# An early normalisation for the last prototype stage, without its dummy products

## The chip, the cores and the metric

The kernel runs on all 8 cores of one Trainium2 chip. The batch of 16 sequences is split, two sequences to a core; the cores exchange nothing. The time is that of one launch in device microseconds, taken on the slowest of the eight cores.

## What is computed

The input x is 16 x 512 x 128 in float32. Six residual steps follow each other:

```python
x = x + 0.5 * L0_ffn(layernorm(x))     # 8 experts, softmax gate with a threshold
x = x + L0_attn(layernorm(x))          # causal attention, 16 heads, latent of 32
x = x + 0.5 * L0_ffn(layernorm(x))
x = x + 0.5 * L1_ffn(layernorm(x))     # prototypes, the two nearest
x = x + L1_attn(layernorm(x))          # local windows, 16 heads mixed by w_th
x = x + 0.5 * L1_ffn(layernorm(x))     # prototypes, the two nearest
```

The step that matters here is the last one, the prototype network:

```python
d2 = x2 + p2[None, :] - 2.0 * (xf @ prototypes.T)          # 32 prototypes
w = softmax(-sqrt(max(d2, 0)) / t); topw, topi = top_k(w, 2)
out = sum over the two of  wt * (A[idx] @ (B[idx] @ xf) + bias[idx])   # rank 16
```

Here `xf` is the normalised row and `wt` the weight of one of the two nearest prototypes, made to sum to one.

## The kernel before

A core holds its two sequences b = 0, 1 in one tile `x_res` (`m.x`), each as four blocks k of 128 rows by 128 columns. Each engine has its own instruction stream, and semaphores order them against each other. Of the eight PSUM banks six (`m.main`) belong to the attention that runs at the time, and two (`m.side`) to whatever stands beside it.

The prototype network is the class `Proto`. It runs as four "uses": 0 and 1 ahead of the local attention for b = 0 and 1, then use 2 for b = 0 and use 3 (`LAST`) for b = 1. Use 2 is the third stage, use 3 the last one. A use is written as 64 ticks per engine. `Side` holds a list of ticks and hands them out between the steps of the attention at a set rate, on each engine by itself; so use 2 lies beside the local attention of b = 1 (`Local`). For use 3 nothing is left to lie beside: its ticks are written one after the other behind the end of the local attention and of use 2 (`side.start(m.after_local[1], 1)`; `side.finish()`).

One use of `Proto` goes as follows. On VectorE, ticks 0 and 1 take the partial statistics of the four blocks (`vector_partials`, L119), 2 to 4 join them to mean and variance (L127 to L144). GpSimd raises the variance to the power -1/2 (L157, tick 5). VectorE writes the normalised rows xn (L168, ticks 9 and 10). ScalarE squares them and sums (L541, ticks 11 and 12), with `squares_out`, a part of `hwT`, as the place for the squares themselves; TensorE transposes xn (L177, tick 12) and ScalarE copies the result to `xnT` (L182). TensorE makes the products with the prototypes (L620 and L623, tick 16), ScalarE the squared distances `d2` (L551). VectorE finds the two smallest (L457 to L499) and makes the weights w, the last of it L523. Meanwhile TensorE makes the "down" products with B (L588), in the last use all four at once into banks of `m.main`. Then come the transpose of w (L630) and its copy (L559), the weighting of the down products on VectorE (L472), their transposes (L601) and copies (L563), the bias product (L642) and the "up" products (L607) into `side[0]`, and the addition to x (L531, tick 63). The sequence is stored when its addition is done (L2185).

Before the change use 3 waits at its tick 0 on VectorE for the addition of use 2. TensorE waits for it too, at tick 12, and then issues 15 dummy products of the identity with itself (`keep_warm`, L50, `WARM_NORM`) ahead of the transposes of xn. Another 15 (`WARM`) stand ahead of the transpose of w. A float32 product appears in the trace as two MATMUL instructions, a transpose as one.

The local attention adds its output to x block by block: `add` in `Local.vector` (L1796), four times for each b.

## Time and profile before

| | us |
|---|---|
| median of 2 timed runs | 478.31 (477.85 and 478.78) |
| the profiled execution | 478.9 |
| its span on the slowest core | 477.3 |
| spans of all cores | 467.6 to 477.3 |
| TensorE busy, share of the span | 81% |
| VectorE, ScalarE, GpSimd busy | 48%, 52%, 34% |

The span runs from the first to the last instruction of the kernel on one core. Times in the rows below are microseconds from the start of the span of the core that they are taken from. A row of the timeline merges neighbouring instructions of one kind; its second number is the time from the first's start to the last's end, and what stands in brackets is the engine's idle time ahead of it and who ended it. PEclk is the share of 2.4 GHz that TensorE was granted: 1.00 is 2.4 GHz, 0.50 is 1.2 GHz.

### The profile page before, as it was taken

Reading aid. Unit: us, or ns where it says so; the run is one execution under the profiler, and the core shown is the slowest. Engines: PE = TensorE matmul, PEld = TensorE weight load, DVE = VectorE, ACT = ScalarE, POOL = GpSimd, SP = SyncE. Lnnn points to the kernel's source line nnn. Section 1 sums busy time; section 2 is a strip of 40 time slices with the busy share of each in tenths; the row PEclk is TensorE's granted clock in tenths of the full one; section 3 lists DMA queues with packets and bytes.
Section 4 is the critical chain, followed back from the end, with each engine's and each line's share of the span. In section 5 each row is a group of like instructions: output and inputs, shape, how many; then the busy total and the mean of one; then the engine's idle time right before and its main releaser. Section 6 shows DMA issues by size and latency. Waiting matters only on the chain. (4 is left out here: it accounts for less than half of the span.)

```text
span 477.3 us, 11452 instructions; the slowest of 8 cores (467.6 to 477.3 us)
## 1 busy us (share of the span) xinstructions
PE 388.8 (81%) x3719; PEld 290.6 (61%) x3719; DVE 229.6 (48%) x650; ACT 245.8 (52%) x884; POOL 161.7 (34%) x228
## 2 busy tenths in 40 slices
PE   4995569979978987995776199949889999889896
PEld 3972355647756666654565076537667887767765
DVE  2215547555654567565662544546254335443341
ACT  1233547876856777685821125644166547653112
POOL 5114005685636374567620101432031112320010
PEclk9799668999998998899999579967989999889979
DMA  6640012303252542110000000000000000000000
GB/s 159 154 127 1 1 35 55 76 15 88 67 142 75 165 120 60 46 44 2 1 1 1 0 1 2 3 1 1 1 3 1 2 1 4 1 3 1 24 0 23
DMA packets 20521, 18.02 MB, mean 38 GB/s; under 512 B 7536, under 2 KB 15536, under 8 KB 20208
## 3 DMA queue, kind: packets, MB, share of 16 engines
q1 hardware_dynamic: 17584, 13.10, 10.8%
q10 hardware_dynamic: 2880, 4.19, 3.0%
q8 instruction: 32, 0.52, 0.5%
q14 instruction: 25, 0.20, 0.1%
HBM read 7.32 MB, written 2.62 MB: 21 GB/s over the span
## 5 line engine op out<-in xcount | busy, mean ns | idle before, releaser
L1412 POOL TENSOR_TENSOR latent_p<-latent_p,latent_rinv 128x512 f32<-128x512 f32 (+1 forms) x96 | 83.6, 899 | 77.5 <-DVE latent_rinv L1280 77.3
L1355 ACT ACTIVATE latent_p<-bank,latent_nmax 128x128 f32<-128x128 f32 (+3 forms) x128 | 67.3, 538 | 23.5 <-DVE latent_nmax L1275 22.2
L1275 DVE TENSOR_REDUCE latent_nmax<-bank 128x1 f32<-128x384 f32 (+3 forms) x88 | 55.3, 637 | 34.6 <-PE bank L1489 34.4
L1487 PE MATMUL bank<-latent_stack,q_stack 128*128 128x128 f32 (+3 forms) x128 | 50.2, 440 | 9.8 <-DVE lat L1259 6.0
L1499 PE MATMUL bank<-ident,latent_p 128*128 128x128 f32 x320 | 46.0, 284 | 12.0 <-POOL latent_p L1412 5.3
L1867 ACT ACTIVATE local_p<-bank,local_nmax 128x65 f32<-128x65 f32 x128 | 38.9, 325 | 21.5 <-DVE local_nmax L1772 21.5
L1729 POOL TENSOR_TENSOR local_p<-local_p,local_rinv 128x256 f32<-128x256 f32 x32 | 19.7, 617 | 86.9 <-DVE local_rinv L1777 86.9
L1499 PEld LDWEIGHTS bank<-ident,latent_p 128*128 128x128 f32 x320 | 36.5, 146 | 17.3 <-issue 17.1
L1363 ACT COPY latent_pT<-bank 128x512 f32<-128x512 f32 x56 | 31.9, 591 | 19.0 <-PE bank L1499 18.7
L1487 PEld LDWEIGHTS bank<-latent_stack,q_stack 128*128 128x128 f32 x128 | 26.3, 208 | 19.7 <-issue 19.4
L363 PE MATMUL bank<-expert_w,moe_xnT 128*128 128x512 f32 x64 | 34.4, 626 | 1.9 <-DVE x_res L228 1.3
L2015 PE MATMUL bank<-M,local_zT 128*128 128x128 f32 x256 | 30.2, 276 | 0.0
L1489 PE MATMUL bank<-causal,identb 128*128 128x128 bf16 x128 | 30.0, 240 | 0.0
L228 DVE SCALAR_TENSOR_TENSOR x_res<-bank,moe_w,x_res 128x128 f32<-128x128 f32 x64 | 22.2, 347 | 15.4 <-PE bank L363 11.0
L2015 PEld LDWEIGHTS bank<-M,local_zT 128*128 128x128 f32 x256 | 29.6, 194 | 0.0
L1512 PE MATMUL bank<-latent_pT,lat 128*32 128x128 f32 x640 | 25.0, 284 | 5.7 <-ACT latent_pT L1363 3.8
L50 PE MATMUL bank<-ident 128*128 128x128 f32 x164 | 25.3, 311 | 4.6 <-POOL ident L750 2.8
L1998 PE MATMUL bank<-local_pT,xwin 64*128 64x512 f32 (+1 forms) x64 | 21.6, 579 | 7.7 <-ACT local_pT L1702 7.7
L1867 ACT ACTIVATION_READ_ACCUMULATOR local_p<-bank,local_nmax 128x1 f32 x128 | 27.5, 215 | 0.0
L50 PEld LDWEIGHTS bank<-ident 128*128 128x128 f32 x164 | 23.5, 222 | 6.5 <-issue 6.3
L1355 ACT ACTIVATION_READ_ACCUMULATOR latent_p<-bank,latent_nmax 128x1 f32 x128 | 27.1, 211 | 0.0
L305 ACT ACTIVATE moe_part<-bank,moe_w 128x128 f32<-128x128 f32 x64 | 19.0, 374 | 13.5 <-PE bank L363 12.8
(233 smaller groups left out, 753.8 us busy)
## 6 DMA issues: line engine op xcount, KB each, us to landing
q_stack<-q_high SPq DMA_DIRECT2D x56, 64.0 KB, 2.0
q_stack<-q_low SPq DMA_DIRECT2D x56, 64.0 KB, 2.0
Wqk<-in_L_attn_w_qkv SPq DMA_DIRECT2D x2, 512.0 KB
products_per_g<-fold_buf ACTq DMA_DIRECT2D x1, 1024.0 KB, 6.6
rows_per_h<-products_per_g ACTq DMA_DIRECT2D x1, 1024.0 KB, 6.1
products_per_h<-fold_buf ACTq DMA_DIRECT2D x1, 1024.0 KB, 4.4
x_res<-in_L_attn_x_bld SPq DMA_DIRECT2D x2, 256.0 KB, 3.8
expert_w<-in_L_ffn_expert_w SPq DMA_DIRECT2D x1, 512.0 KB, 7.7
```

The costliest lines, as they stand in the source:

```text
L50: nc.tensor.matmul(bank[:, 0:P], m.ident[:, :], m.ident[:, :], start=True, stop=True)
L363: nc.tensor.matmul(m.side[half], self.xnT[:, k * P:(k + 1) * P], m.expert_w[:, half * L:(half + 1) * L], start=True, stop=True).then_inc(s ...
L1275: nc.vector.tensor_reduce(self.nmax[:, u % 2, j0:j1], self.scored(u, beat), AX.X, ALU.max, negate=True).then_inc(self.mx.sem, 1)
L1355: nc.scalar.activation(self.p[:, u % self.PBUFS, j, 0:n], self.scored(u, beat)[:, j - j0, :], ACT.Exp, bias=self.nmax[:, u % 2, j:j + 1], ...
L1363: nc.scalar.copy(self.pT[:, u % 2, k, :], self.bank(job)).then_inc(self.back[False].sem, 1)
L1412: last = nc.gpsimd.tensor_tensor(pu, pu, bc(self.rinv[:, u % 4, j:j + 2], 2, end - start), ALU.mult)
L1487: nc.tensor.matmul(bank[:, j - j0, :], self.qS[:, (b * NG + g) % 2, j, qb * P:(qb + 1) * P], self.latS[:, b, 0:(qb + 1) * P], start=True, ...
L1489: last = nc.tensor.matmul(bank[:, j - j0, qb * P:(qb + 1) * P], m.identb[:, :], m.causal[:, :], start=False, stop=True, skip_group_check=True)
L1499: last = nc.tensor.transpose(bank[:, j * P:(j + 1) * P], self.p[:, u % self.PBUFS, j, k * P:(k + 1) * P], m.ident[:, :])
L1512: last = nc.tensor.matmul(bank[j * LD:(j + 1) * LD, 0:P], self.lat[:, b, k, :], self.pT[:, u % 2, k, j * P:(j + 1) * P], start=(k == 0), s ...
L1867: last = nc.scalar.activation(self.p[:, v % self.PBUFS, g, u % 2 * KW:(u % 2 + 1) * KW], self.scored(u)[:, g, :], ACT.Exp, bias=self.nmax[ ...
L2015: last = nc.tensor.matmul(bank[:, 0:D], self.zT[:, h, k * P:(k + 1) * P], m.M1[:, h, :], start=False, stop=(h == H - 1))
```

## The change

The last use no longer waits for the addition of the third stage before it normalises. Its rows belong to b = 1, while the third stage works on b = 0, so that the two don't touch the same rows of x.

- The partial statistics of blocks 0 to 2 of b = 1 are taken within the local attention, each behind the next block's addition; that of block 3 stands at tick 0 of the last use.
- The addition of use 2 to x (`add`) moves on VectorE from the end of use 2 to behind tick 10 of use 3, that is behind the normalised rows.
- The transposes of xn go to `main[0]` in place of `side[0]`, as the third stage's sums are still in `side[0]`.
- ScalarE's squares wait for the third stage's "up" products, which read `hwT`, and TensorE's closing bias product waits for the third stage's addition, which reads `side[0]`.
- Both groups of 15 dummy products are taken out, with the wait in front of the first.

```diff
--- before.py
+++ after.py
@@ -413,7 +413,6 @@
 
     TICKS = 64
     LAST = 2 * NB - 1
-    WARM, WARM_NORM = 15, 15
     WEIGH_AT, DOWN_AT, TURN_AT, BACK_AT, UP_AT = (42, 46, 47, 59), (29, 46, 50, 57), (49, 53, 58, 61), (45, 57, 61, 63), (60, 62, 62, 62)
 
     def __init__(self, nc, sb, m):
@@ -442,6 +441,9 @@
     def down_bank(self, use, k):
         return self.m.main[k] if use == self.LAST else self.m.side[0]
 
+    def norm_bank(self, use):
+        return self.m.main[0] if use == self.LAST else self.m.side[0]
+
     def turn_bank(self, use, k):
         return self.m.main[NT + k % 2] if use == self.LAST else self.m.side[1]
 
@@ -472,15 +474,21 @@
             nc.vector.tensor_tensor(self.hw[:, k % 2], self.down_bank(use, k).rearrange("p (n r) -> p n r", r=RANK),
                                     bc(self.w[:, k, :], 2, RANK), ALU.mult).then_inc(self.hw_done.sem, 1)
 
+        def add(use, b):
+            dve.wait_ge(self.o.sem, self.o.at(use))
+            xb = m.x[:, b * NT:(b + 1) * NT, :]
+            nc.vector.tensor_tensor(xb, xb, m.side[0].rearrange("p (k o) -> p k o", o=D), ALU.add).then_inc(self.done.sem, 1)
+
         def tick(use, b, t):
             if t == 0:
-                if use:
+                if use and use != self.LAST:
 
                     dve.wait_ge(self.done.sem, self.done.at(use - 1))
                 dve.wait_ge(*m.x_for_proto[use])
-                norm.vector_partials(use, b, (0, 1))
+                norm.vector_partials(use, b, (NT - 1,) if use == self.LAST else (0, 1))
             elif t == 1:
-                norm.vector_partials(use, b, (2, 3))
+                if use != self.LAST:
+                    norm.vector_partials(use, b, (2, 3))
             elif t == 2:
                 norm.vector_sums(dve, use)
             elif t == 3:
@@ -489,6 +497,9 @@
                 norm.vector_var(dve, use)
             elif t in (9, 10):
                 norm.vector_apply(dve, use, b, ((0, 1), (2, 3))[t - 9])
+                if t == 10 and use == self.LAST:
+
+                    add(use - 1, b - 1)
             elif 20 <= t < 25:
                 if t == 20:
                     dve.wait_ge(self.near.sem, self.near.at(use))
@@ -525,10 +536,8 @@
                 if t == self.WEIGH_AT[0]:
                     dve.wait_ge(self.w_done.sem, self.w_done.at(use))
                 weigh(use, self.WEIGH_AT.index(t))
-            elif t == 63:
-                dve.wait_ge(self.o.sem, self.o.at(use))
-                xb = m.x[:, b * NT:(b + 1) * NT, :]
-                nc.vector.tensor_tensor(xb, xb, m.side[0].rearrange("p (k o) -> p k o", o=D), ALU.add).then_inc(self.done.sem, 1)
+            elif t == 63 and use != self.LAST - 1:
+                add(use, b)
         return tick
 
     def scalar(self, act):
@@ -537,13 +546,16 @@
         def tick(use, b, t):
             if t in (11, 12):
                 act.wait_ge(self.norm.xn_done.sem, self.norm.xn_done.at(use))
+                if use == self.LAST:
+
+                    act.wait_ge(self.o.sem, self.o.at(use - 1))
                 for k in ((0, 1), (2, 3))[t - 11]:
                     last = nc.scalar.activation(self.squares_out[:, k, :], self.norm.xn[:, k, :], ACT.Square,
                                                 accum_out=self.x2[:, k:k + 1])
                 if k == NT - 1:
                     last.then_inc(self.sq.sem, 1)
             elif t == 14:
-                self.norm.scalar(act, use, m.side[0], self.xnT[:, :])
+                self.norm.scalar(act, use, self.norm_bank(use), self.xnT[:, :])
             elif t == 18:
                 act.wait_ge(self.sq.sem, self.sq.at(use))
                 act.wait_ge(self.cross.sem, self.cross.at(use))
@@ -611,10 +623,7 @@
 
         def tick(use, b, t):
             if t == 12:
-                if use == self.LAST:
-                    pe.wait_ge(self.done.sem, self.done.at(use - 1))
-                    keep_warm(nc, m, m.side[0], self.WARM_NORM)
-                norm.tensor(pe, use, m.side[0])
+                norm.tensor(pe, use, self.norm_bank(use))
             elif t == 16:
                 pe.wait_ge(norm.out.sem, norm.out.at(use))
                 nc.tensor.matmul(m.side[1][:, 0:P].rearrange("p (k n) -> p k n", n=NPROTO), m.ident[:, :], bc(m.proto_sq[:, :], 1, NT),
@@ -624,8 +633,6 @@
                                             m.protoT[:, :], start=False, stop=(k == NT - 1), skip_group_check=True)
                 last.then_inc(self.cross.sem, 1)
             elif t == 43:
-                if use == self.LAST:
-                    keep_warm(nc, m, m.side[0], self.WARM)
                 pe.wait_ge(self.w_done.sem, self.w_done.at(use))
                 nc.tensor.transpose(m.side[1][:, 0:P], self.w[:, :, :].rearrange("p k n -> p (k n)"),
                                     m.ident[:, :]).then_inc(self.wt_ps.sem, 1)
@@ -637,6 +644,9 @@
             if t == self.UP_AT[0]:
 
                 pe.wait_ge(self.hw_done.sem, self.hw_done.at(use))
+                if use == self.LAST:
+
+                    pe.wait_ge(self.done.sem, self.done.at(use - 1))
                 if use == 0:
                     pe.wait_ge(m.proto_b_loaded, 16 * NT)
                 nc.tensor.matmul(m.side[0], self.wT[:, :], m.proto_b[:, :, :].rearrange("p k o -> p (k o)"),
@@ -1794,6 +1804,10 @@
                     dve.wait_ge(self.biased.sem, self.biased.at(b))
                 xk = m.x[:, b * NT + k, :]
                 nc.vector.tensor_tensor(xk, xk, self.bank(job)[:, 0:D], ALU.add).then_inc(self.added.sem, 1)
+                if b == NB - 1 and k:
+
+                    dve.wait_ge(self.added.sem, self.added.at(b, k))
+                    m.proto.norm.vector_partials(m.proto.LAST, b, (k - 1,))
 
         nc.vector.memset(self.xnT[:, :, :], 0.0).then_inc(self.cleared.sem, 1)
         nc.vector.memset(self.qk[:, :, :, 1, 0:QW], 0.0).then_inc(self.cleared.sem, 1)
```

On VectorE, at the end of the local attention and of the third stage, this stands before the change (L1796 is the last local addition, L531 the third stage's addition, L168 xn):

```order
L1796 TENSOR_TENSOR x_res<-x_res,bank 128x128 [waits local_attended]
L531 TENSOR_TENSOR x_res<-x_res,bank 128x512 [waits proto_up]
L119 BN_STATS proto_bn<-x_res 128x6 [waits proto_x_added,local_x_added]
L119 BN_STATS proto_bn<-x_res 128x6 x3
L127 TENSOR_TENSOR proto_sums<-proto_bn 128x4 [waits proto_bn_partials]
L128 TENSOR_TENSOR proto_sums<-proto_bn 128x4
L129 SCALAR_TENSOR_TENSOR proto_sums<-proto_bn 128x4
L136 TENSOR_SCALAR proto_mean<-proto_sums 128x4 [waits proto_sums]
L137 SCALAR_TENSOR_TENSOR proto_sums<-proto_sums 128x4
L144 SCALAR_TENSOR_TENSOR proto_var_eps<-proto_sums 128x4 [waits proto_square_of_difference]
L168 TENSOR_SCALAR proto_xn<-x_res,proto_mean,proto_rstd 128x128 [waits proto_mean_var,proto_rstd,proto_xn_transposed]
```

And this after it (the local addition is now L1806, the third stage's addition L480):

```order
L1806 TENSOR_TENSOR x_res<-x_res,bank 128x128 [waits local_attended]
L119 BN_STATS proto_bn<-x_res 128x6 [waits local_x_added] x2
L127 TENSOR_TENSOR proto_sums<-proto_bn 128x4 [waits proto_bn_partials]
L128 TENSOR_TENSOR proto_sums<-proto_bn 128x4
L129 SCALAR_TENSOR_TENSOR proto_sums<-proto_bn 128x4
L136 TENSOR_SCALAR proto_mean<-proto_sums 128x4 [waits proto_sums]
L137 SCALAR_TENSOR_TENSOR proto_sums<-proto_sums 128x4
L144 SCALAR_TENSOR_TENSOR proto_var_eps<-proto_sums 128x4 [waits proto_square_of_difference]
L168 TENSOR_SCALAR proto_xn<-x_res,proto_mean,proto_rstd 128x128 [waits proto_mean_var,proto_rstd,proto_xn_transposed]
L168 TENSOR_SCALAR proto_xn<-x_res,proto_mean,proto_rstd 128x128 x3
L480 TENSOR_TENSOR x_res<-x_res,bank 128x512 [waits proto_up]
```

The addition of the third stage has moved from ahead of the four partials to behind xn, and of the partials two are left here; the other two stand further up, behind the local additions of blocks 1 and 2.

On TensorE, from the third stage's last "up" products to the transpose of the weights, before (L607 up, L50 dummies, L177 transposes of xn, L620 to L588 distances and down products, L630 the transpose of w):

```order
L607 MATMUL bank<-AT,proto_hwT 128x128 [waits proto_downT_copied]
L607 MATMUL bank<-AT,proto_hwT 128x128 x3
L50 MATMUL bank<-ident 128x128 [waits proto_x_added]
L50 MATMUL bank<-ident 128x128 x14
L177 MATMUL bank<-ident,proto_xn 128x128 [waits proto_xn]
L177 MATMUL bank<-ident,proto_xn 128x128 x3
L620 MATMUL bank<-proto_sq,ident 128x128 [waits proto_xnT]
L623 MATMUL bank<-protoT,proto_xnT 128x32 x4
L588 MATMUL bank<-BT,proto_xnT 128x512 x4
L50 MATMUL bank<-ident 128x128 x15
L630 MATMUL bank<-ident,proto_w 128x128 [waits proto_weights]
```

After (L619 up, L629, L632 and L600 distances and down, L637 the transpose of w):

```order
L619 MATMUL bank<-AT,proto_hwT 128x128 [waits proto_downT_copied]
L619 MATMUL bank<-AT,proto_hwT 128x128 x3
L177 MATMUL bank<-ident,proto_xn 128x128 [waits proto_xn]
L177 MATMUL bank<-ident,proto_xn 128x128 x3
L629 MATMUL bank<-proto_sq,ident 128x128 [waits proto_xnT]
L632 MATMUL bank<-protoT,proto_xnT 128x32 x4
L600 MATMUL bank<-BT,proto_xnT 128x512 x4
L637 MATMUL bank<-ident,proto_w 128x128 [waits proto_weights]
L613 MATMUL bank<-ident,proto_hw 128x128 [waits proto_down_weighted,proto_weightsT_copied]
```

Both groups of L50 are gone, and with the first the wait for the third stage's addition; the transposes now follow the up products with a wait for xn alone.

## Rows read from the trace of the kernel before

**Rows 1.** The view of the cores.

```profile
core 2: 477.3 us, clock 0.911
...
core 5: 473.0 us, clock 0.910
```

**Rows 2.** Timeline of core 2: start us, busy us, engine, line, operation.

```profile
442.43 0.29 DVE L1796 TENSOR_TENSOR x_res<-x_res,bank 128x128 f32<-128x128 f32 x1 [3.62 <-PE bank L2015]
...
444.35 2.84 PE L607 MATMUL bank<-AT,proto_hwT 128*128 128x128 f32 x24
...
447.30 0.69 DVE L531 TENSOR_TENSOR x_res<-x_res,bank 128x512 f32<-128x512 f32 x1 [4.58 <-PE bank L607]
...
448.13 3.59 PE L50 MATMUL bank<-ident 128*128 128x128 f32 x30 [0.94 <-DVE x_res L531]
448.16 0.87 DVE L119 BATCH_NORM_STATS2 proto_bn<-x_res 128x6 f32<-128x128 f32 x4 [0.17 <-DVE x_res L531]
...
451.38 1.12 DVE L168 TENSOR_SCALAR proto_xn<-x_res,proto_mean,proto_rstd 128x128 f32<-128x128 f32 x4 [1.33 <-POOL proto_rstd L157]
452.59 0.31 ACT L541 ACTIVATE proto_hwT<-proto_xn 128x128 f32<-128x128 f32 x1 [7.40 <-DVE proto_xn L168]
...
454.48 0.77 PE L620 MATMUL bank<-proto_sq,ident 128*128 128x128 f32 x2 [1.21 <-ACT proto_xnT L182]
```

**Rows 3.** Stretches of core 2: length, busy PE, PEld, DVE, ACT, POOL, then PEclk.

```profile
432.00:447.30 15.30, 15.19 (x103) 11.47 (x100) 3.75 (x6) 4.18 (x8) 0.40 (x1) 1.00 0.00 1
447.30:454.48 7.18, 4.21 (x34) 3.87 (x35) 3.38 (x15) 1.75 (x9) 1.01 (x1) 0.99 0.15 40
454.48:465.74 11.26, 11.26 (x49) 7.96 (x49) 5.59 (x19) 1.12 (x5) 2.23 (x2) 0.70 0.00 0
465.74:473.89 8.15, 6.93 (x53) 5.77 (x51) 1.29 (x2) 2.51 (x5) 0.00 (x0) 1.00 0.01 2
```

**Rows 4.** The same of core 0.

```profile
440.32:447.50 7.18, 4.21 (x34) 3.87 (x35) 3.38 (x15) 1.75 (x9) 1.01 (x1) 1.00 0.13 38
447.50:455.91 8.41, 8.14 (x48) 6.06 (x49) 4.30 (x17) 1.12 (x5) 2.23 (x2) 1.00 0.00 0
455.91:464.27 8.36, 7.01 (x51) 5.83 (x51) 2.58 (x5) 2.51 (x5) 0.00 (x0) 1.00 0.01 2
```

**Rows 5.** Timeline of core 2, inside the local stage.

```profile
431.79 0.62 POOL L1729 TENSOR_TENSOR local_p<-local_p,local_rinv 128x256 f32<-128x256 f32 x1 [2.31 <-DVE local_rinv L1777]
...
433.77 0.60 PE L1978 MATMUL bank<-ident,local_p 128*128 128x128 f32 x4
```

**Rows 6.** Timeline of core 2, from the distances to the weights.

```profile
455.04 1.75 PE L623 MATMUL bank<-protoT,proto_xnT 128*128 128x32 f32 x8
...
462.39 3.51 PE L50 MATMUL bank<-ident 128*128 128x128 f32 x30
...
463.49 0.29 DVE L523 TENSOR_TENSOR proto_w<-proto_first,proto_small 128x128 f32<-128x128 f32 x1
...
465.74 0.27 PE L630 MATMUL bank<-ident,proto_w 128*128 128x128 f32 x1
```

**Rows 7.** Timeline of core 0, the same place and the closing products.

```profile
448.61 3.68 PE L588 MATMUL bank<-BT,proto_xnT 128*128 128x512 f32 x8
...
455.47 0.29 DVE L523 TENSOR_TENSOR proto_w<-proto_first,proto_small 128x128 f32<-128x128 f32 x1
...
455.91 0.30 PE L630 MATMUL bank<-ident,proto_w 128*128 128x128 f32 x1 [0.27 <-DVE proto_w L523]
...
459.06 1.10 PE L642 MATMUL bank<-proto_b,proto_wT 128*128 128x512 f32 x2
```

**Rows 8.** Stretches of core 2 with a low clock, and one ahead of it.

```profile
314.40:328.00 13.60, 10.93 (x99) 8.06 (x100) 5.62 (x21) 6.32 (x31) 4.37 (x5) 0.50 0.01 2
451.72:454.40 2.68, 0.63 (x5) 0.42 (x4) 0.78 (x4) 1.75 (x9) 0.00 (x0) 0.99 0.01 3
454.40:461.20 6.80, 6.72 (x16) 4.16 (x17) 2.54 (x9) 0.82 (x4) 1.69 (x2) 0.50 0.00 0
```

## Prediction

> **What bounds the kernel now.** The view of the cores comes first [rows 1]: the time is that of the slowest core, core 2 with 477.3 us, 4.3 behind the next one, core 5. So I read core 2, and take core 0 beside it as the same program under another clock. The timeline of core 2's end [rows 2] shows a plain relay. The third prototype stage's last "up" products (L607) end at 444.35+2.84 = 447.19, VectorE adds them to x at 447.30 (L531; I call this moment T), and only then does the last stage begin: four partials, the sums, GpSimd's power, the normalised rows xn (end 452.50), squares on ScalarE from 452.59, then the copy of the transposed rows, then the first distance product L620 at 454.48, T+7.18. From T on no local attention is left to stand beside it, so every wait of this chain is time.
>
> The windows of that stretch [rows 3] and core 0's own three pieces [rows 4] tell the rest. The first pieces are equal, 7.18 and 7.18. The second differ, 11.26 against 8.41, and so does the clock in them: a mean of 0.70 of 2.4 GHz on core 2, 1.00 on core 0. The third are 8.15 and 8.36. From T to the last addition core 2 needs 26.59, core 0 23.95: a low clock costs core 2 2.64 us there.
>
> **The change part by part.**
>
> 1. *The normalisation moves ahead of T.* The four partials now stand behind the local additions; only two of them are left when the last of these (L1796) ends at 442.43+0.29 = 442.72. Before [rows 2], from the end of L531 (447.99) to the end of xn (451.38+1.12 = 452.50) it took 4.51 us with four partials in 0.87; each partial more adds about (0.87-0.29)/3 = 0.19, taking 0.29 for one by the addition of the same size. So xn is ready at about 442.72+4.51-0.39 = 446.84, 0.35 before the products end. TensorE's four transposes stand behind L607 in its queue and go to main bank 0, which is free; they start at once and end within 0.63, less than the squares take. The squares write into the buffer that L607 reads, and their new wait, for the end of the "up" products, ends at about T. From there to L620 stays 454.48-452.59 = 1.89. L620 stands at T+1.89 instead of T+7.18: **-5.29 us**.
>
> 2. *The addition to x of the third stage* is now queued behind xn on VectorE. Its wait still ends at T, and what stands behind it (the first minimum) is due only after the squares and distances. It holds nothing up: 0. TensorE's new wait for it stands ahead of the closing bias product, ten microseconds later: 0. The store goes when it went before: 0.
>
> 3. *Partials inside the local stage.* One comes behind each of the last three additions, some 0.2 us each on VectorE, with a RECIPROCAL behind it that GpSimd waits for. At 431.27 that makes GpSimd's 431.79 some 0.2 later; its result, ready at 432.41, is wanted by the transposes L1978 at 433.77 [rows 5]. Cover of 1.3 us: 0. With no cover it would be three times 0.29, 0.9.
>
> 4. *The first 15 dummy products* ran beside the statistics (448.13 to 451.72) and ended before xn. Taking them out frees nothing: 0 in itself.
>
> 5. *The second 15.* On core 2 they are in the way [rows 6]. The weights are ready at 463.49+0.29 = 463.78, but the dummies run until 462.39+3.51 = 465.90 and the transpose of the weights L630 starts at 465.74, 1.96 late; on core 0 it starts 455.91-455.76 = 0.15 behind the weights [rows 7]. That is 1.81, of which 0.21 comes back in the third piece (8.36 against 8.15), as the weighted rows then end last: **-1.60 us**.
>
> 6. *The low clock on the distances.* From L620 to the weights' start core 2 takes 463.49-454.48 = 9.01, core 0 455.47-447.50 = 7.97. The difference, 1.04, lies in L620 and L623 (1.75 us for eight products). The clock fell at 454.4, after 2.7 us in which TensorE was busy for 0.63, with the four transposes [rows 8]. After the change the products come 1.3 us after the transposes end, and these directly behind dense work, so I expect full clock for them: **-1.04 us**. If it falls a little later, under the L588 products, that costs nothing: they take 3.68 at full clock and twice that at most, and are wanted 7 us after they start.
>
> 7. *What the dummies gave.* On core 0 they filled the wait from the end of L588 (448.61+3.68 = 452.29) to L630 (455.91): 3.62 us, in which TensorE is now idle. Then come 8.36 us of which 7.01 are products [rows 4]. If the clock stays at 2.4 GHz the cost is 0; if it is at 1.2 for all of it, at most 7.01 more. The nearest row is core 2's own low stretch, 454.4 to 461.2 [rows 8]: 6.8 us, begun after a thin stretch, ended after TensorE had been busy for 6.72 of it. Laid from the end of the new gap on (T+10.3), it reaches T+17.1. The dense closing part starts with L642, on core 0 at 459.06, T+18.74, and so at T+13.45 after the 5.29 of point 1 [rows 7]. Ahead of it two groups of four transposes stand between VectorE's products; four products of that size stream in 4 x 2.84/24 = 0.47 at full clock [rows 2] and in twice that at half, +0.9 for both. L642 then starts at T+14.35, and of the 2.75 us left to T+17.1 half is lost, +1.4: +2.3, and since the stretch may as well begin earlier in the gap, **+2.2 us**. I take this value: idle time of this length has no row in this chain that kept its clock, but the range keeps both ends.
>
> The Trainium skill, "TensorE: Matmul & The Clock Gate", section "Why this matters for your kernels", warns against idle gaps between bursts of matmuls, since the clock falls back to half and has to be earned anew by sustained work. It speaks against point 7's lower end and for its middle; by it alone the sum would be the one with +2.2.
>
> Sum for core 2: -5.29-1.60-1.04+2.2 = -5.7 us. The profiled execution took 478.9 in all (span 477.3, 1.6 around it), which gives 473.2; the median of the two timed ones is 478.31, 0.6 lower, which gives **472.6**. Core 5, the next, has 473.0 of span and its own low stretch to lose; it stays below core 2.
>
> **The rivals.**
>
> A. *No low clock at all behind the gap.* L588 may drain late enough (low clock under it, as in point 6) to leave only a short gap. Then the term of +2.2 goes: 478.3-7.9 = 470.4. For it: in L588 work at low clock fills more of the wait. Against: on core 2 the clock fell after less idleness than 3.6 us.
>
> B. *Half clock from L620 to the end.* Terms 6 and 7 turn: no gain of 1.04 and up to 7.01: 478.3-5.29-1.60+7.0 = 478.4 at the very worst; with one recovery on the way 475 to 477. Against: no stretch of dense work in these rows stayed low to its end.
>
> C. *The slowest core has no low stretch to lose.* If in the timed runs the slowest core looks like core 0 in its tail, only 5.29 is there and 2.2 is paid: 475.2. The three executions at 477.9 to 478.9 speak for a repeating pattern, thus against.
>
> D. *The clock falls in the third stage (slower).* The partials hold the RECIPROCALs, GpSimd's product and the local transposes back; TensorE's gaps before 432 grow and the clock falls under the 15.19 us of products between 432.0 and T [rows 3]. Each microsecond of them at half clock costs one half of the stretch: the 6.8 us of [rows 8] cost 3.4, the 13.6 us of the long one there 6.8, which gives 479.4, slower than now. It decides from a low stretch of 11.4 us on, since that eats the 5.7. Against: the cover of 1.3 us in point 3 and TensorE's fullness there.
>
> **How the numbers follow.** Chances: the forecast 0.50, A 0.22, B 0.10, C 0.09, D 0.03; the rest, 0.06, is for other luck with the clock ahead of T, which puts T at 440.32 on core 0 and at 447.30 on core 2. The likeliest case gives 472.6. The range runs from 470.0 (A with a little noise) to 476.5 (C and the milder half of B). Two per cent of 478.3 are 9.6 us, about what a measurement of this kernel can tell from no change: below 468.7 none of the cases ends unless the slowest core's early luck turns too (0.05); above 487.9 only D in a grosser form and that luck (0.02); the rest within (0.93).
>
> **What would show it.** In the profile after: T to L620 of 1.9 us on every core; xn ended before T; squares starting at T, released by TensorE; L620 and L623 in 0.5 and 1.0; L630 0.15 to 0.3 behind the weights; from T to the last addition 18.7 us on a core with full clock, 20 to 21 on one with a low stretch. The prediction is wrong if L620 still stands over 3 us behind T, if the clock is low under L623, or if the tail takes over 23 us.

## The result and the profile after

The changed kernel takes 472.18 us (median of 11 runs, 469.3 to 509.88) against 478.12 for the kernel before (10 runs, 475.31 to 481.28): a ratio of 0.9868, 95% interval 0.9829 to 0.9908, or 6.3 us less, with 4.4 and 8.2 as the ends. In some executions, of either kernel, one die runs the whole launch at a lower clock and takes some per cent longer (509.88 is one, with clocks of 0.763 to 0.798 on cores 0 to 3), and ratios and intervals here leave such executions out. The forecast was 472.6. The profiled execution took 469.65.

The view of the cores, of the changed kernel, to set beside [rows 1]:

```profile
core 0: 463.0 us, clock 0.919
...
core 5: 468.1 us, clock 0.905
```

Core 5 is now the slowest. I call the time of a core from T (the third stage's addition to x, L480 now) to the start of its last addition the *tail*. The timeline of core 5's end, of the changed kernel, answers to [rows 2, 6, 7]:

```profile
438.83 0.29 DVE L1806 TENSOR_TENSOR x_res<-x_res,bank 128x128 f32<-128x128 f32 x1 [3.62 <-PE bank L2029]
439.03 0.48 DVE L119 BATCH_NORM_STATS2 proto_bn<-x_res 128x6 f32<-128x128 f32 x2
...
441.86 1.12 DVE L168 TENSOR_SCALAR proto_xn<-x_res,proto_mean,proto_rstd 128x128 f32<-128x128 f32 x4 [1.33 <-POOL proto_rstd L157]
...
443.43 0.60 PE L177 MATMUL bank<-ident,proto_xn 128*128 128x128 f32 x4
443.69 0.31 ACT L553 ACTIVATE proto_hwT<-proto_xn 128x128 f32<-128x128 f32 x1 [2.10 <-PE bank L619]
443.70 0.69 DVE L480 TENSOR_TENSOR x_res<-x_res,bank 128x512 f32<-128x512 f32 x1 [0.71 <-PE bank L619]
...
445.58 0.46 PE L629 MATMUL bank<-proto_sq,ident 128*128 128x128 f32 x2 [1.55 <-ACT proto_xnT L182]
...
445.87 0.98 PE L632 MATMUL bank<-protoT,proto_xnT 128*128 128x32 f32 x8
...
446.69 5.38 PE L600 MATMUL bank<-BT,proto_xnT 128*128 128x512 f32 x8
...
453.54 0.29 DVE L534 TENSOR_TENSOR proto_w<-proto_first,proto_small 128x128 f32<-128x128 f32 x1
...
453.98 0.30 PE L637 MATMUL bank<-ident,proto_w 128*128 128x128 f32 x1 [1.92 <-DVE proto_w L534]
...
464.70 0.69 DVE L480 TENSOR_TENSOR x_res<-x_res,bank 128x512 f32<-128x512 f32 x1 [7.02 <-PE bank L619]
```

The normalised rows (L168) end at 441.86+1.12 = 442.98, 0.72 ahead of T. The transposes L177 stand directly behind the last "up" products, the squares (L553) start with T, released by them. The first distance product L629 starts at 445.58, T+1.88. The distances run at full speed (0.46 and 0.98 us). The down products (L600) took 5.38 us where core 0 of before took 3.68 [rows 7], and they end at 452.07, T+8.37. TensorE then waits 1.92 us for the weights, and the tail is 464.70-443.70 = 21.00.

The stretches of core 5, of the changed kernel, cut at L629 and L637, and two low ones behind (columns: time, then busy time of each engine, the granted clock PEclk, DMA share and GB/s):

```profile
core 5: us, PE busy (x) PEld busy (x) DVE busy (x) ACT busy (x) POOL busy (x), PEclk, DMA share, GB/s
443.70:445.58 1.88, 0.33 (x4) 0.12 (x2) 0.68 (x1) 1.73 (x9) 0.00 (x0) 1.00 0.07 22
445.58:453.98 8.40, 6.48 (x19) 3.12 (x19) 4.29 (x17) 1.12 (x5) 2.23 (x2) 0.80 0.09 26
453.98:464.70 10.72, 9.74 (x51) 7.85 (x51) 2.67 (x4) 2.61 (x5) 0.00 (x0) 0.68 0.01 2
447.47:450.88 3.41, 3.41 (x5) 1.33 (x4) 2.27 (x8) 0.30 (x2) 1.32 (x2) 0.50 0.00 0
454.30:461.13 6.83, 5.98 (x21) 4.47 (x22) 2.38 (x4) 2.02 (x4) 0.00 (x0) 0.50 0.01 2
```

And of core 0, whose closing part stayed at full clock:

```profile
440.89:442.77 1.88, 0.33 (x4) 0.12 (x2) 0.69 (x1) 1.73 (x9) 0.00 (x0) 1.00 0.11 27
442.77:451.17 8.40, 6.48 (x18) 3.12 (x19) 4.30 (x17) 1.12 (x5) 2.23 (x2) 0.80 0.10 27
451.17:459.63 8.46, 7.12 (x51) 5.83 (x51) 2.58 (x4) 2.51 (x5) 0.00 (x0) 1.00 0.00 0
```

Beside [rows 3, 4] the first piece shrank from 7.18 to 1.88 on both cores. The second is 8.40, against 11.26 on core 2 and 8.41 on core 0 of before: the low clock in it lies under the down products alone and costs nothing. The third grew from 8.15 to 10.72 on core 5, and only from 8.36 to 8.46 on core 0. All eight cores by their tails, read in the same way (low stretches of the closing part counted from T):

| | before | changed |
|---|---|---|
| T | 440.32 to 447.30 | 440.67 to 443.70 |
| L620/L629 | T+7.18 | T+1.88 |
| tail, most cores | 23.93 to 23.97 (6 cores) | 20.27 to 20.32 (6 cores, low T+13.3 to T+16.7) |
| tail, others | 26.59 (core 2), 26.50 (core 5) | 18.75 (core 0, none low), 21.01 (core 5, low T+10.6 to T+17.4) |

The longest tail went from 26.59 to 21.01, -5.58. The profiled executions differ by 9.25 because T of the slowest core also fell by 3.6; the spread of T over cores and executions is as large as that (below), so it isn't put down to the change.

### The profile page after: what moved, and what is told of

Same layout as the page of the kernel before. It is cut to its first block and busy times, and to the rows that moved or that the text cites. A ratio compares the mean times of both kernels' runs of the same rounds, so it can differ in the third digit from the quotient of the medians.

```text
span 468.1 us, 11336 instructions; the slowest of 8 cores (463.0 to 468.1 us)
## 1 busy us (share of the span) xinstructions
PE 382.2 (82%) x3659; PEld 284.2 (61%) x3659; DVE 230.3 (49%) x650; ACT 245.9 (53%) x884; POOL 161.7 (35%) x228
## 5 line engine op out<-in xcount | busy, mean ns | idle before, releaser
L1497 PE MATMUL bank<-latent_stack,q_stack 128*128 128x128 f32 (+3 forms) x128 | 51.4, 449 | 8.4 <-DVE lat L1269 6.1
L1373 ACT COPY latent_pT<-bank 128x512 f32<-128x512 f32 x56 | 32.1, 591 | 17.3 <-PE bank L1509 16.7
L1522 PE MATMUL bank<-latent_pT,lat 128*32 128x128 f32 x640 | 26.0, 293 | 5.5 <-ACT latent_pT L1373 3.7
L2012 PE MATMUL bank<-local_pT,xwin 64*128 64x512 f32 (+1 forms) x64 | 20.4, 551 | 7.7 <-ACT local_pT L1712 7.7
L1522 PEld LDWEIGHTS bank<-latent_pT,lat 128*32 128x32 f32 x640 | 17.0, 115 | 14.2 <-issue 13.2
L575 ACT COPY proto_hwT<-bank 128x512 f32<-128x512 f32 x16 | 9.4, 586 | 27.6 <-PE bank L613 27.6
```

Source lines behind the costliest of these rows:

```text
L1373: nc.scalar.copy(self.pT[:, u % 2, k, :], self.bank(job)).then_inc(self.back[False].sem, 1)
L1497: nc.tensor.matmul(bank[:, j - j0, :], self.qS[:, (b * NG + g) % 2, j, qb * P:(qb + 1) * P], self.latS[:, b, 0:(qb + 1) * P], start=True, ...
L1522: last = nc.tensor.matmul(bank[j * LD:(j + 1) * LD, 0:P], self.lat[:, b, k, :], self.pT[:, u % 2, k, j * P:(j + 1) * P], start=(k == 0), s ...
L2012: nc.tensor.matmul(z, self.xwin[k, b, w // 2, :], pT, start=True, stop=True).then_inc(self.z.sem, 1)
```

## The experiments

Each was timed beside the kernel before on the same chip. "One run" is the time of the profiled execution alone; there the tail says more than the time, as T moves the latter by some microseconds. L50 is the dummy product in all of them; where lines are added, the transpose of the weights is L640.

### The dummies out, nothing else (e1_before_no_dummies)

```diff
-    WARM, WARM_NORM = 15, 15
+    WARM, WARM_NORM = 0, 0
```

> The kernel before without either group of 15 dummy products, nothing else changed. T is the start of the third stage's addition to x. Theory (the gain is the early normalisation, and it is also what lets the dummies go): T to the first distance product stays 7.2 us; TensorE is idle for 5.4 us behind T, so the clock is at 0.5 under the distance products on all eight cores (1.0 us more), and from T to the last addition every core takes 25.0 to 27.3 us. Time within 2 us of before, 477.5 to 480. Rival (the dummies were only in the way, and their removal is what gained): tails at or below 23.95 on all cores, time 2 to 5 us below before.

475.82 us against 476.85: ratio 0.9979, interval 0.9945 to 1.0012. The windows and the timeline of core 2:

```profile
444.83:455.07 10.24, 7.17 (x19) 4.70 (x20) 3.14 (x11) 2.64 (x13) 1.94 (x2) 0.50 0.00 1
458.44:466.79 8.35, 7.01 (x51) 5.82 (x51) 2.58 (x5) 2.52 (x5) 0.00 (x0) 1.00 0.01 2
```

```profile
447.08 1.09 PE L177 MATMUL bank<-ident,proto_xn 128*128 128x128 f32 x4 [5.45 <-DVE proto_xn L168]
...
449.55 1.75 PE L623 MATMUL bank<-protoT,proto_xnT 128*128 128x32 f32 x8
```

TensorE is idle for 5.45 us ahead of L177. Within that time, at 444.83, the clock falls, and it stays at half until 455.07, under transposes, distances and most of the down products. It is back at full clock for the closing part, which takes 8.35. The tail is 25.05 on all eight cores, in the middle between the 23.95 and the 26.5 that the kernel with dummies has. The tail came where it was expected, the time below it. So taking the dummies out is worth nothing by itself in either direction, to within 0.6% one way and 0.1% the other: the gain needs the early normalisation. What the second group is worth beside it is the question of the next two.

### The second dummies put back (e2_after_15_dummies, e3_after_8_dummies)

The edit of e2; e3 has 8 in place of 15.

```diff
             elif t == 43:
+                if use == self.LAST:
+                    pe.wait_ge(self.done.sem, self.done.at(use - 1))
+                    keep_warm(nc, m, m.side[0], 15)
```

> The changed kernel with the second group of 15 dummy products back, ahead of the transpose of the weights. Theory: they last 3.4 us and start when the down products end, about T+8.3 under the low clock that the changed kernel has there, so the transpose of the weights comes 1.2 to 1.5 us late (T+11.6 to 11.9 instead of T+10.3), and the clock stays at 1.0 in the closing part: tail 19.6 to 20.0 us on all eight cores, against 18.7, 20.3 and 21.0 now. Rival (they fit into the wait): tail 18.7 on all eight.

> The changed kernel with 8 dummy products at that place, as many as last 1.8 us. Theory: they end by T+10.2, the weights are not held up, the clock stays at 1.0 in the closing part, and the tail is 18.7 to 18.9 us on all eight cores; the slowest core gains 1.6 to 2.3 us, the median about 470.5. Rival (the low clock in the closing part has another cause than the idle stretch): tails of 20.3 to 21.0 stay on most cores, time as now.

With 15: 469.62 (one run). With 8: 468.73 (4 runs) against 476.85, ratio 0.9849, interval 0.9771 to 0.9928. No core has a low stretch in its closing part in either. Core 0's timeline, first with 15, then with 8:

```profile
451.17 3.51 PE L50 MATMUL bank<-ident 128*128 128x128 f32 x30
...
452.81 0.29 DVE L534 TENSOR_TENSOR proto_w<-proto_first,proto_small 128x128 f32<-128x128 f32 x1
...
454.52 0.27 PE L640 MATMUL bank<-ident,proto_w 128*128 128x128 f32 x1
```

```profile
450.88 1.95 PE L50 MATMUL bank<-ident 128*128 128x128 f32 x16
...
452.52 0.29 DVE L534 TENSOR_TENSOR proto_w<-proto_first,proto_small 128x128 f32<-128x128 f32 x1
...
452.96 0.30 PE L640 MATMUL bank<-ident,proto_w 128*128 128x128 f32 x1
```

The 15 last 3.51 us in a wait of 1.9, and hold the weights' transpose back: it starts 1.42 behind the weights' end (452.81+0.29), with 8 it is 0.15. The tail is 19.81 with 15 and 18.74 to 18.77 with 8, on all eight cores each, against 20.3 and 21.01 of the changed kernel. That gives the term of point 7: what is paid for an idle TensorE is some 1.56 us on six cores and 2.26 on core 5 (20.31 and 21.01 less 18.75). And it gives the early normalisation by itself, on cores without a low stretch in either closing part: 23.94 before, 18.74 with the 8 dummies, 5.20 less. By time the 8 dummies are not told from the changed kernel, since the two intervals overlap widely.

### The gap ahead of the distances filled (e4_after_gap_filled)

Five dummy products go between the transposes of xn and the first distance product, where TensorE waits for ScalarE.

```diff
                 norm.tensor(pe, use, self.norm_bank(use))
+                if use == self.LAST:
+                    pe.wait_ge(*m.x_for_proto[use])
+                    keep_warm(nc, m, m.main[NT + 1], 5)
```

> The changed kernel with 5 dummy products between the transposes of the normalised rows and the first distance product, 1.1 us of the 1.6 us in which TensorE waits there. Theory: the clock then does not fall at T+3, the down products end at T+6.4 instead of T+8.3, the idle stretch ahead of the weights grows from 2 to 3.9 us, and the clock falls later and under more of the closing part: tail 20.3 to 22.5 us on all eight cores, none at 18.7. Rival (more work for TensorE can only help): tail 18.7 on all cores.

472.92 (one run). Timeline and windows of core 0:

```profile
444.49 3.68 PE L600 MATMUL bank<-BT,proto_xnT 128*128 128x512 f32 x8
```

```profile
448.17:451.42 3.25, 0.00 (x0) 0.00 (x0) 2.22 (x11) 0.30 (x1) 1.12 (x1) 1.00 0.00 0
451.42:458.25 6.83, 5.74 (x19) 3.96 (x20) 2.88 (x5) 2.03 (x4) 0.00 (x0) 0.50 0.00 0
451.78:462.19 10.41, 9.57 (x51) 7.57 (x51) 2.67 (x5) 2.61 (x5) 0.00 (x0) 0.69 0.00 0
```

The down products run at full clock, 3.68 us, and end 1.7 earlier. Nothing waits for them; TensorE is idle for all of the first window and a little more (3.61 us), and now every core has the long low stretch of 6.8 us right in the closing part. The tail is 20.64 to 20.69 on the eight. The low clock under the down products had filled the wait: without it six cores lose 0.4 us of tail (20.68 against 20.3), and core 5, which had the long low stretch already, gains 0.3. This kernel has just the idle time (3.6 us) that point 7 had assumed, and the long low stretch laid where point 7 laid it.

### The partials back at the start of the last use (e5_partials_late)

```diff
-                norm.vector_partials(use, b, (NT - 1,) if use == self.LAST else (0, 1))
+                norm.vector_partials(use, b, range(NT) if use == self.LAST else (0, 1))
...
-                if b == NB - 1 and k:
-                    dve.wait_ge(self.added.sem, self.added.at(b, k))
-                    m.proto.norm.vector_partials(m.proto.LAST, b, (k - 1,))
```

> The changed kernel with all four partial statistics behind the last local addition, none inside the local attention. Theory (the normalised rows are ready ahead of T with room to spare, and the partials in the local stage cost nothing there): the rows end 0.4 to 0.6 us later, at about T-0.2 instead of T-0.7, which may just reach the transposes; the first distance product stays at T+1.9 and the tail at 18.7, or 20.3 to 21.0 with a low stretch. Rival (taking the partials early is what makes the gain): the first distance product at T+2.3 or later.

474.01 (one run, in which one core had T at 450.28). Core 0's timeline:

```profile
438.44 0.87 DVE L119 BATCH_NORM_STATS2 proto_bn<-x_res 128x6 f32<-128x128 f32 x4
...
441.67 1.12 DVE L168 TENSOR_SCALAR proto_xn<-x_res,proto_mean,proto_rstd 128x128 f32<-128x128 f32 x4 [1.33 <-POOL proto_rstd L157]
...
442.92 0.69 DVE L480 TENSOR_TENSOR x_res<-x_res,bank 128x512 f32<-128x512 f32 x1
...
444.82 0.46 PE L629 MATMUL bank<-proto_sq,ident 128*128 128x128 f32 x2 [1.26 <-ACT proto_xnT L182]
```

The four partials take 0.87, xn ends 0.13 ahead of T instead of 0.72, and L629 still stands at T+1.90. The tails are 18.77 (one core), 20.3 (six) and 20.98 (one), those of the changed kernel. The early partials bought 0.6 us that nobody waits for.

### ScalarE's copy ahead of its squares (e6_copy_first)

The squares move behind the copy of the transposed rows, so that the products no longer wait for them.

```diff
-            if t in (11, 12):
+            if t in ((15, 16) if use == self.LAST else (11, 12)):
...
-                for k in ((0, 1), (2, 3))[t - 11]:
+                for k in ((0, 1), (2, 3))[(t - 11) % 4]:
```

> The changed kernel with ScalarE's copy of the transposed rows ahead of the four squares in the last use. Theory (behind T the squares, 1.2 us on ScalarE, are what the distance products wait for, the transposes being done at T+0.3): the first distance product at T+1.1 instead of T+1.9, the weights end at T+9.4 instead of T+10.15, tail 18.0 us at full clock, 19.5 to 20.3 with a low stretch. Rival (the squares, now last, hold up the squared distances): the first distance product at T+1.1, but the weights at T+10 or later.

469.61 (one run). Timeline and windows of core 0:

```profile
442.34 0.46 PE L629 MATMUL bank<-proto_sq,ident 128*128 128x128 f32 x2 [0.82 <-ACT proto_xnT L182]
```

```profile
447.13:450.59 3.46, 0.00 (x0) 0.00 (x0) 2.43 (x11) 0.30 (x1) 1.11 (x1) 1.00 0.00 0
451.14:457.96 6.82, 6.05 (x21) 4.54 (x22) 2.29 (x4) 2.01 (x4) 0.00 (x0) 0.50 0.00 0
```

L629 starts at T+1.15 and the weights are ready at T+9.41, 0.73 earlier. But TensorE stays at full clock through the down products, is then idle for 3.61 us, and closes with 6.8 us at half clock: a tail of 20.3 on six cores, 18.94 on two. It is e4 again: 0.73 won ahead, and on six cores as much lost behind.

### Copy first, with dummies, and the bias product earlier (e7, e8, e9)

e8 is e6 with the 15 dummies of e2. e7 and e9 also send the bias product (L642 of before) ahead of the third group's transposes, behind which it stood, and have 8 and 15 dummies:

```diff
-            if t == self.UP_AT[0]:
+            if t == (54 if use == self.LAST else self.UP_AT[0]):
-                pe.wait_ge(self.hw_done.sem, self.hw_done.at(use))
+                pe.wait_ge(self.hw_done.sem, self.hw_done.at(use, 2 if use == self.LAST else NT))
```

> The best version that the runs so far point to: the changed kernel with the copy ahead of the squares, the closing bias product moved between the second and the third group of transposes, where TensorE waits for VectorE, and 8 dummy products ahead of the transpose of the weights. Theory: 0.75 us from the copy, 0.5 to 0.7 from the bias product, full clock in the closing part: tail 17.3 to 17.6 us on all eight cores, against 18.74 with the dummies alone; time 1.2 us below that version, ratio to before about 0.98. Rival (other phases of the clock): a low stretch in the closing part on some cores, tail 18.5 to 19.5 there.

> The copy ahead of the squares, and all 15 dummy products back ahead of the transpose of the weights. In e6 and e7 the down products ran at full clock and ended at T+5.94, which left 3.6 us to the weights, and the clock was at 0.5 from T+9.9 on. 15 dummies last 3.4 us and fill T+5.9 to T+9.3. Theory (the idle stretch decides, not the number): no low stretch between T and the end on any core, weights' transpose at T+9.55, tail 18.0 us on all eight. Rival (the clock falls for the thin stretch ahead of the distance products, or the dummies come late): tail 19 us or more on some cores.

> The same with the closing bias product between the second and the third group of transposes. Theory: it streams for 0.85 us in a wait of 0.6, delays the third group by 0.1 to 0.2, and is gone from behind it: tail 17.2 to 17.4 us on all eight cores, 1.0 below e7, 1.4 below the changed kernel at full clock and 3.0 to 3.7 below it with a low stretch. Rival (it holds the third group and with it VectorE's last product up by its whole length): tail 17.9 or more.

e7: 467.99 (6 runs) against 477.86, ratio 0.984, interval 0.9783 to 0.9896. e8: 474.09 (one run). e9: 470.73 (6 runs, one of them 508.55) against 478.55, without an interval. Windows of core 0, e7 first, then e9:

```profile
447.13:450.92 3.79, 1.96 (x18) 1.79 (x16) 2.56 (x11) 0.30 (x1) 1.12 (x1) 1.00 0.00 0
450.92:459.72 8.80, 8.02 (x51) 6.85 (x51) 2.67 (x4) 2.61 (x5) 0.00 (x0) 0.81 0.00 0
```

```profile
448.53:452.14 3.61, 3.34 (x30) 3.18 (x30) 2.44 (x11) 0.30 (x1) 1.12 (x1) 1.00 0.00 0
452.14:459.65 7.51, 6.69 (x51) 5.77 (x51) 2.58 (x5) 2.51 (x5) 0.00 (x0) 1.00 0.00 0
```

e7 missed its tail: 18.34 to 18.39 on the eight cores, where 17.3 to 17.6 was expected. The 8 dummies that filled the changed kernel's wait are too few for this one: TensorE is busy for 1.96 of 3.79 us, and behind that the clock falls for 3.4 us, which makes a mean of 0.81 over the closing part's 8.80 us. (This mean is made of 0.50 and 1.00, and is not the level of the next paragraph.) With 15 they fill 3.34 of 3.61, and the closing part has 7.51 at full clock: a tail of 17.06 on four cores of e9 (17.2 to 17.4 on all eight was expected). e8, with 18.0 expected on all eight, has 18.02 on six and 21.57 and 20.27 on the two others. The bias product's move is worth 18.02-17.06 = 0.96 of it (e8 against e9, the cores at full clock).

The other cores of e9 show something that neither theory had. A window of core 2, over the local stage ahead of T:

```profile
421.00:446.00 25.00, 25.00 (x211) 20.61 (x206) 8.90 (x30) 7.18 (x25) 2.24 (x3) 0.81 0.01 2
```

Four cores of e9 and two of e8 were granted 0.81 of 2.4 GHz from about 414 us on, some 32 us ahead of T, with stretches at 0.50 in between. In e9 their tails are 19.41 to 20.73, and their T is 446.10 to 447.52 where the other four have 440.60 to 442.89: they set the time.

### Both finalists once more on one chip (e10_changed_kernel_again, e11_best_again)

e10 is the changed kernel and e11 the kernel of e9, to tell whether the 0.81 comes with the dummies.

> The changed kernel as it is, on the same chip as e11, as the measure for it. Expected: tails of 18.7 (no low stretch), 20.3 and 21.0 us, and the spread of T over the cores of 6 to 8 us that every run had. In e8 and e9 three and four of the eight cores were granted 0.81 of the clock from about T-24 on. Theory (that comes from the chip and its load ahead of T, not from the dummies behind T): it is as frequent here as in e11. Rival (15 dummies bring it): none here, some in e11.

> The kernel of e9 once more, beside the changed kernel on the same chip. Theory: tail 17.06 on cores at full clock, 1.7 below the changed kernel's best and 3.2 below its usual 20.3; time 2 to 3.5 us below e10. Rival (the 15 dummies cost as much by a lower granted clock as they save): time within 1 us of e10.

Against 479.38 of the kernel before: e10 472.88 (7 runs), ratio 0.9862, interval 0.9827 to 0.9897; e11 471.52 (8 runs), ratio 0.9816, interval 0.9774 to 0.9858. Windows of core 6 of the changed kernel, e10:

```profile
421.61:446.32 24.71, 24.71 (x191) 20.32 (x180) 8.54 (x28) 7.20 (x26) 2.24 (x3) 0.81 0.01 2
```

The 0.81 is there without a dummy product, on cores 6 and 7, and on as many cores as in e11 (2 and 3); e10's expectation counts three such cores in e8, where there are two. It holds to the end of both, but for 6.8 us at 0.50 from T+2.6 on. Their tails in the changed kernel are 20.47 and 20.45, close to the 20.3 of cores at full clock. Core 3 of e11, at 0.81 too:

```profile
446.91 5.78 PE L600 MATMUL bank<-BT,proto_xnT 128*128 128x512 f32 x8
...
452.52 4.17 PE L50 MATMUL bank<-ident 128*128 128x128 f32 x30
...
453.77 0.29 DVE L534 TENSOR_TENSOR proto_w<-proto_first,proto_small 128x128 f32<-128x128 f32 x1
...
456.52 0.31 PE L640 MATMUL bank<-ident,proto_w 128*128 128x128 f32 x1
```

There the down products take 5.78, the dummies 4.17, and the transpose starts 456.52-454.06 = 2.46 behind the weights. Its tail is 20.73, so that all that e11 wins on a core at full clock (17.06 on six cores) is lost there. Core 2, at 0.81 as well but without a half-clock stretch under the down products, has 19.41, which is still 1.06 less than the changed kernel's 20.47. By the medians of all executions e11 beats the changed kernel by 1.4 us, by the two ratios (0.9862-0.9816, of 479.38) by 2.2; 2 to 3.5 were expected. The intervals overlap, with those of e3 and e7 too. e11 has the lowest ratio, but that it is the best version is not shown.

## The prediction, point by point

**Points 1 and 2 held.** L629 stands at T+1.88 on all eight cores; T+1.89 was forecast. xn ended 0.72 ahead of T (0.35 ahead of the products' end, or 0.46 ahead of T, was forecast), and e5 shows that even 0.13 is enough. The addition to x held nothing up.

**Point 3 held.** In the timeline of the changed kernel's core 5 the GpSimd product released by the RECIPROCAL (local_rinv, L1787) that now stands behind a partial, and the transposes that want it:

```profile
428.37 0.61 POOL L1739 TENSOR_TENSOR local_p<-local_p,local_rinv 128x256 f32<-128x256 f32 x1 [2.63 <-DVE local_rinv L1787]
...
430.17 0.60 PE L1992 MATMUL bank<-ident,local_p 128*128 128x128 f32 x4
```

GpSimd ends at 428.98 and is wanted at 430.17: 1.2 us of cover (1.3 with [rows 5]).

**Points 4 and 5.** The first dummies did not set the path, as said, but "frees nothing" holds only with the early normalisation: in e1, without them, the four transposes run at half clock (1.09 us). The second dummies: the transpose of the weights stood 1.96 behind the weights' end on core 2 of before and stands 0.15 behind it on core 5 now (453.98-453.83). e2 made the term's effect again (1.42 behind, a tail 1.07 longer than with 8). Points 1, 5 and 6 together, -7.93, can be set beside e3, where nothing is paid for point 7: its 18.74 is 7.85 below core 2 of before.

**Point 6 held, but narrowly.** The distances took 0.98 to 1.01 on every core, the full-clock time. But the last of them ends at T+3.15 (445.87+0.98-443.70), and the clock fell at T+2.98 to T+3.12 on seven cores, just as they ended, and at T+3.77 on core 5. A microsecond earlier, and most of the term would have been lost. That the dense work just ahead kept the clock up until then is argued, not shown, and the margin was luck. The fall lay under the down products, which took 5.38 instead of 3.68 and were not waited for.

**Point 7 is the step that failed**, though its sum did not. It put the idle time at 3.62 us and the low stretch at T+10.3 to T+17.1 on the slowest core. But the lengthened down products, which point 6 allowed for, were not carried over into point 7: they end at T+8.37 and leave only 1.9 us. On six cores the clock then fell three microseconds later, at T+13.3, and for 3.4 us instead of 6.8, at a cost of 1.56; on core 0 not at all. On core 5 it fell at T+10.6 for 6.83 us and cost 2.26, where +2.2 was worked out. That the size came out on the core that set the time, and with it the sum (-5.7 against a measured -5.58 between the longest tails), is luck: it was worked out for an idle time of 3.6 us that was not there. Core 5 differs from the six ahead of T already. Its last half-clock stretch before T begins 23.5 us ahead of T, that of the other seven cores 24.2 to 24.3, and the one under the down products comes later on it by as much (T+3.77 against T+2.98 to T+3.12). What spares core 0 is not shown: core 7 has the same wait, and its low stretch under the down products begins at T+3.11 as core 0's at T+3.12, but it has the one at T+13.3. Two experiments made the assumed 3.6 us of idleness real (e4, e6), and in them eight and six cores have the long low stretch; e4's cost 1.93 (20.68-18.75). The Trainium skill, "TensorE: Matmul & The Clock Gate", section "Why this matters for your kernels", ties a fall of the clock to idle gaps between bursts; the traces agree, with 3.6 us idle in e4 and the clock at 0.50 on all eight cores behind it. A filled wait kept it at 1.00 (e3). The changed kernel shows the fall behind a wait of 1.92 us too, at once on core 5, 3 us later on six cores, and on core 0 not at all.

**The rivals.** A, no low clock behind the gap, is what core 0 shows (tail 18.75) and what e3 makes of all eight; it was not the slowest core's case. B did not come: the distances were at full clock, and no closing part stayed low to its end. C said that a core with a quiet tail sets the time. 23.95 to 20.3 is -3.6, outside the interval of the ratio (4.4 to 8.2 less), and 26.5 to 21.0 inside it. So much speaks for long tails in the timed runs of before, but these have no trace: how often the slowest core had one is not shown. The core spans of the timed executions point the same way. Where both kernels ran again for e10, the median over all cores, taken as for the ratio, fell from 472.6 to 468.85, by 3.75, and the slowest core's span from 477.45 to 470.9, by 6.55. Shorter tails and an earlier T are not told apart in that. D did not come. The mean clock from 400 to 432 us is 0.89 on seven cores and 0.95 on one, before and after; from 432 to 440 it is 1.00 on all, as on core 5 of the changed kernel:

```profile
400.00:432.00 32.00, 28.65 (x409) 21.17 (x409) 13.81 (x47) 17.47 (x82) 7.50 (x11) 0.89 0.01 2
432.00:440.00 8.00, 8.00 (x58) 6.37 (x57) 3.07 (x9) 1.77 (x3) 0.00 (x0) 1.00 0.00 1
```

## What to carry to other kernels

Work that does not need the result of the last wait goes ahead of it, and only as much as is needed to be ready by then: the whole normalisation brought 5.3 us of a tail of 24, the part of it that was pushed further still brought nothing (e5). After such a move, work out anew how long each engine stands idle ahead of the dense part, with the clock that the products in between will have; filler is sized to that wait, since too little leaves the clock low (e7) and too much stands in the way (e2, and core 3 of e11). With eight cores, read each core's tail from its own T: the time follows the worst core, and a gain on the other seven doesn't show.

## What was not expected

- **A low clock that fills a wait.** On every core of the changed kernel TensorE ran at 0.50 for 3.4 us under the down products at no cost. e4 and e6 took that away, and the closing part got 6.8 us of low clock on eight and on six cores, where only core 5 had it. For all the faster products the tails are 20.68 and mostly 20.3, no better than the 20.3 of most cores with the slow ones.
- **A third level of the clock.** 0.81 was granted to two or four cores from about 414 us on, through the dense work ahead of T and into the tail, in e8 to e11, and in none of the nine other profiles. e8 and e9 ran on one chip, e10 and e11 on another, e1 to e7 on two further ones, so it may go with the chip; e10 shows that it doesn't need the dummies. The Trainium skill's "TensorE: Matmul & The Clock Gate", in its warning on the peak-current limiter, tells of 13/16 of the clock for a whole die once three of its cores run dense matmuls. 13/16 is 0.8125, and the level agrees; that it takes the whole die does not: in e10 cores 6 and 7 have it while cores 4 and 5 don't. And the same local stage runs on all eight cores in the nine profiles without it.
- **The spread ahead of T.** T of the slowest core was 447.30 before, 443.70 after, and 450.28 in e5, while the other seven of e5 have 441.01 to 444.46. It moves the time by as much as the change did. Much of it goes with the clock earlier in the kernel. Seven cores of e3, e4, e6, e8, e10 and e11 have T at 445.7 to 447.3 without any 0.81, and all seven were at half clock for 34.1 us from about 47 us on, as core 7 of e4 (T 447.31) here:

```profile
47.60:81.70 34.10, 23.33 (x78) 16.16 (x78) 17.33 (x51) 15.57 (x47) 5.90 (x7) 0.50 0.12 31
```

No other core has more than 20.5 us on end at half clock there. The two remaining late cores without 0.81 (T 447.30 before, 450.28 in e5) have 13.7 us at half clock from 314.4 and 317.4 on, and 3.4 more from 348.5 and 351.5 on; no other core has both. Why the same code gets one or the other stays open.
